# First band of a graph-attention kernel: first chunk in two halves of rows, late rows loaded between units, preparation steps moved

**Profiler page.** The page is one execution under the profiler, slowest core; times in us unless marked ns, Lnnn a source line. Parts: engine busy times, 40 slices in busy tenths (PEclk is TensorE's granted clock), DMA queues, the critical chain, the costliest instruction groups (busy, mean ns, idle before and its releaser), DMA issues.

```text
span 1014.0 us, 21306 instructions
## 1 busy us (share of the span) xinstructions
PE 956.4 (94%) x8432; PEld 952.1 (94%) x8432; DVE 842.2 (83%) x833; ACT 529.2 (52%) x363; POOL 52.4 (5%) x138
## 2 busy tenths in 40 slices
PE   4649879999999999999999999999999999999996
PEld 4649879999999999999999999999999999999996
DVE  5737767989888998889888998889888898889885
ACT  4546655465445645455545654556455654546420
POOL 3613220000000000000000000000000000000000
PEclk9869999999999999999999999999999999999998
DMA  9999999999999999999999999999999999999800
GB/s 264 290 286 270 213 212 253 264 309 295 353 283 293 269 318 331 297 291 272 354 299 290 268 322 327 294 295 265 352 298 302 259 324 329 294 294 276 246 0 24
DMA packets 276946, 280.73 MB, mean 277 GB/s; under 512 B 9697, under 2 KB 272033, under 8 KB 276897
## 3 DMA queue, kind: packets, MB, share of 16 engines
q1 hardware_dynamic: 140816, 144.53, 53.8%
q10 hardware_dynamic: 136080, 135.58, 49.9%
HBM read 275.84 MB, written 4.23 MB: 276 GB/s over the span
## 4 chain that ended last, share of the span: by engine, by line
PE 90%; SPq 4%; DMA 3%; issue 2%; DVE 1%; ACT 0%; ACTq 0%
PE ps L1003 88%; DMA raw<-in_adj 3%; SPq L184 2%; SPq L193 1%; PE ps L975 1%; PE ps L965 0%; PE ps L1012 0%; DVE big L826 0%; DVE big L837 0%; DVE obuf L840 0%; ACT gate L444 0%; SPq L214 0%; DVE big L834 0%; SPq L204 0%; ACT big L409 0%
## 5 line engine op out<-in xcount | busy, mean ns | idle before, releaser
L1003 PE MATMUL ps<-wh,weights 128*128 (+1 forms) x8192 | 923.4, 276 | 8.0 <-DVE weights L724 8.0
L1003 PEld LDWEIGHTS ps<-wh,weights 128*128 128x128 f32 x8192 | 921.3, 193 | 9.0 <-issue 6.8
L724 DVE SCALAR_TENSOR_TENSOR weights<-big,beta 128x1024 f32<-128x1024 f32 x512 | 646.4, 1275 | 128.8 <-PE ps L1003 126.9
L444 ACT ACTIVATE gate<-raw 128x4096 uint8<-128x4096 int32 x126 | 456.5, 3623 | 405.9 <-DVE big L708 386.4
L708 DVE STREAM_TRANSPOSE big<-gate 128x1024 int32<-128x1024 int32 x127 | 157.1, 1237 | 4.1 <-ACT gate L444 3.9
L975 PE MATMUL ps<-wext,big 128*128 128x130 f32 x128 | 19.7, 308 | 12.3 <-issue 11.6
L975 PEld LDWEIGHTS ps<-wext,big 128*128 128x128 f32 x128 | 17.8, 217 | 13.7 <-issue 13.7
L471 ACT ACTIVATE big<-ps,rden 128x128 f32<-128x128 f32 x56 | 23.1, 412 | 12.2 <-issue 12.2
L671 DVE TENSOR_TENSOR wh<-ps,wh 128x512 f32<-128x512 f32 x16 | 10.8, 674 | 15.3 <-ACT beta L421 15.3
L472 ACT ACTIVATE big<-ps,rden 128x128 f32<-128x128 f32 x56 | 23.4, 418 | 0.0
L965 PE MATMUL ps<-identf,obuf 128*128 128x128 f32 x32 | 6.5, 349 | 16.1 <-ACT obuf L401 15.7
(11 more groups left out here) (92 smaller groups left out, 113.7 us busy)
## 6 DMA issues: line engine op xcount, KB each, us to landing
raw<-in_adj ACTq DMA_DIRECT2D x256, 512.0 KB, 10.8
raw<-in_adj SPq DMA_DIRECT2D x256, 512.0 KB, 10.8
out_x<-obuf SPq DMA_DIRECT2D x28, 128.0 KB, 10.7
xs<-in_x SPq DMA_DIRECT2D x24, 128.0 KB, 11.5
big<-r_rows SPq DMA_DIRECT2D x6, 512.0 KB, 14.0
xs<-in_x ACTq DMA_DIRECT2D x8, 128.0 KB, 4.6
out_x<-obuf SPq DMA_DIRECT2D x4, 64.0 KB, 1.7
out_x<-obuf ACTq DMA_DIRECT2D x4, 64.0 KB, 2.0
```

The costliest lines, as they stand in the source:

```text
L444: nc.scalar.activation(gate[:, u % GATE_SLOTS, :, :], raw[:, u % RAW_SLOTS, :, :], ACT.Sign)\
L724: nc.vector.scalar_tensor_tensor(weights[:, v % WT_SLOTS, :], rbc[:, half, :], beta[:, bass.ds(jt, 1)], turned_bytes[:, chunk, v // QUAD, ...
L1003: ins = nc.tensor.matmul(acc[half][:, t // BANK_TILES, t % BANK_TILES, 0:FD], weights[:, u % WT_SLOTS, t * P:(t + 1) * P], moving, start=s ...
```

**Starting point.**

| what | value |
|---|---|
| median of three runs | 1016.66 us (1013.93 to 1019.99) |
| the profiled execution | 1015.67 us, its span 1014.0 us |
| PE busy | 956.4 us (94% of the span) |
| DVE busy | 842.2 us (83%) |
| ACT busy | 529.2 us (52%) |
| POOL busy | 52.4 us (5%) |
| DMA | 280.73 MB, mean 277 GB/s |

**Task.**

```python
h = max(layernorm(x), 0)
Wh = h @ W
s1, s2 = Wh @ a1, Wh @ a2
e = leaky_relu(s1[:, None] + s2[None, :], 0.2)
attention = softmax(where(adj > 0, e, -9e15), axis=1)
out = x + elu(attention @ Wh)
```

**Modification.** It has three parts, all in band 0.

1. **First chunk in two halves of rows.** The eight steps of chunk 0 are done twice: first for the 512 rows of unit 0 (`weigh_half`, 4 matmuls a step), then for those of unit 1 (`weigh_other_half`). The separate treatment of unit 1's first words goes; unit 1 gets an ordinary gate and turn.
2. **Loads.** Three chunks of x instead of four are issued before the units, by both queues. Chunks 3 to 7 are issued by SP alone, one after each even unit 0, 2, 4, 6, 8. ACT issues its half of unit 1 after its first `normalise`, not at the start.
3. **Places.** `z_of_products` makes the first `zcol` from PSUM, ahead of `take_products`; `turn_z(0)` goes ahead of `turn(2)`; POOL takes `normalise(1, 0)` from ACT; the statistics, seeds, turns, relus, products, factors and takes of groups 4 to 15 move to other steps.

The core of the diff:

```diff
 sync:
-            for k in range(1, EARLY + AHEAD):
+            for k in range(1, EARLY + 1):
                 for group in (0, 1):
                     load_x(sp, k, group)
             for u in range(RAW_SLOTS):
                 load_unit(sp, 0, u, (0, 1))
-                if u >= AHEAD:
-                    for group in range(4):
-                        load_x(sp, EARLY + u, group)
-            for k in range(EARLY + RAW_SLOTS, CHUNKS):
-                for group in range(4):
-                    load_x(sp, k, group)
+                if u % 2 == 0:
+                    load_rows(EARLY + 1 + u // 2)
...
                 for u in range(RAW_SLOTS, UNITS):
                     sp.wait_ge(gate_ready, u - RAW_SLOTS + 1)
                     load_unit(sp, 0, u, (0, 1))
+                    if u % 2 == 0 and EARLY + 1 + u // 2 < CHUNKS:
+                        load_rows(EARLY + 1 + u // 2)
 scalar:
-            for k in range(EARLY + AHEAD):
+            for k in range(EARLY + 1):
                 for group in (2, 3):
                     load_x(act, k, group)
-            for u in range(2):
-                load_unit(act, 0, u, (2, 3))
+            load_unit(act, 0, 0, (2, 3))
...
             normalise(0, 0)
+            load_unit(act, 0, 1, (2, 3))
             deviations(1)
             relu(0)
             relu(1)
-            normalise(1, 0)
...
-                    first_words(0, 0, first_gates)
+                    first_words()
                     load_ahead(0)
+                    exp_rows(0)
                     relu(2)
                     relu(3)
-                    exp_rows(0)
...
-                    for u in range(2, UNITS):
+                    for u in range(1, UNITS):
                         form_gates(0, u)
                         if u < UNITS - 1:
                             load_ahead(u)
...
-                        if u % 2 == 0 and u >= 6:
-                            relu(2 * n)
-                        if u % 2 == 1 and u >= 7:
+                        if u >= 9 and u % 2 == 1:
+                            source_factors(2 * n)
+                            source_factors(2 * n + 1)
+                        if 7 <= u < UNITS - 1 and u % 2 == 1:
+                            relu(2 * n + 2)
+                        if u >= 8 and u % 2 == 0:
                             relu(2 * n + 1)
-                        if u % 2 == 0 and u >= 6:
-                            source_factors(2 * n - 2)
-                            source_factors(2 * n - 1)
-                        if u % 2 == 0 and 4 <= u <= 12:
+                        if 8 <= u < UNITS - 2 and u % 2 == 0:
                             normalise(n + 1, 0)
                             normalise(n + 1, 1)
 vector:
+                def first_chunk():
+                    dve.wait_ge(r_ready, 1)
+                    dve.wait_ge(turned_ready, 1)
+                    for v in range(STEPS):
+                        weigh_half(v)
+                        if v == 1:
+                            statistics(3, 0)
+                        if v == 3:
+                            statistics(3, 1)
+                    turn_ahead(1)
+                    dve.wait_ge(turned_ready, 2)
+                    for v in range(STEPS):
+                        weigh_other_half(v)
+                        if v == 1:
+                            seeds(3)
+                        if v in (2, 3):
+                            take_products(v)
+                        if v == 3:
+                            z_of_tiles(TILES, TILES, 4)
+                        if v in (4, 6):
+                            statistics(4, v // 2 - 2)
+                        if v == 5:
+                            turn_ahead(2)
+                    turn_ahead(3)
...
+                            if c == 1 and v in (1, 2):
+                                take_products(v + 3)
+                            if c >= 2 and c + 1 < CHUNKS and v in (5, 6):
+                                take_products(2 * c + v - 3)
 tensor:
+                    for v in range(STEPS):
+                        if v == 2:
+                            products(2)
+                        if v == 4:
+                            products(3)
+                        if v == 6:
+                            turn(4)
+                        multiply_half(v, 0, half_ready, half_used)
+                    for v in range(STEPS):
+                        if v == 1:
+                            turn(5)
+                        if v == 6:
+                            products(4)
+                            products(5)
+                        multiply_half(v, 1, weights_ready, weights_used)
...
+                            if u == 1 and n < CHUNKS:
+                                turn(2 * n)
+                            if u == 5 and n < CHUNKS:
+                                turn(2 * n + 1)
+                            if (c, u) == (1, 3):
+                                pe.wait_ge(wh_ready, 6)
                                 turn_z(1)
+                            if (c, u) == (1, 7):
                                 pe.wait_ge(r_ready, 2)
-                                products(4)
-                                products(5)
-                            if u == 7 and EARLY < n < CHUNKS:
-                                products(2 * n)
-                                products(2 * n + 1)
+                                products(6)
+                                products(7)
+                            if 3 <= c < CHUNKS - 1 and u == 2:
+                                products(2 * c + 2)
+                                products(2 * c + 3)
```

**Effect.** Change in run time: -3.1%.

The changed kernel takes 985.16 us (median of four runs, 983.03 to 987.64) against 1015.29 in the same set: ratio 0.969, 95% interval 0.9667 to 0.9713, so 3.1% faster. The forecast was 985; that it lies 0.2 us from the median is luck, as the four runs spread over 4.6 us. The profiled execution took 983.03 us, its span 981.4; that of before had 1014.0. The difference of the spans is 32.6 us; the prediction's sum was 31.1.

The account below looks back on a forecast made before the run. PE was taken to bound the kernel, with all gain in band 0: its end moves from 200.5 to 50.7 + 2 + 116.7 = 169.4 us, 31.1 off 1015.67, so 984.6, said as 985; range 976 to 1003.

Parts of the forecast that it names:

- The loads: Band 0: SP's queue at 0.172 MB/us, with 6.10 MB up to unit 3, brings unit 3 at 44.6 us.
- The first chunk: Band 0, chunk 0: PE starts at about 25 us, ends about 44.5; unit 3 lets chunk 1 start at 50.7.
- The cover: Band 0: room of chunk 0's work under unit 3's load before chunk 1, 4 us on DVE and 6 on PE.
- From chunk 1 on: Band 0, chunks 1 to 7: PE bounds with 116.7 us of work, ending band 0 at 169.4 us.
- The slow clock: Start of chunk 1: PE runs slow after idling from 44.5 to 50.7 us, costing 2 us.
- The moved steps at no cost: Band 0: moved products, relus, factors, seeds and statistics were costed at nothing.
- The 15.7 us wait: Kernel before, band 0: PE idle 15.69 us until 65.14 for chunk 3's normalised rows, behind unit 4's gate on ACT.
- The product waits: Rival: PE's 3.33 us waits for products stay in five chunks of band 0, 16.7 in all: 1001 us; chance 0.15.
- the pool: Rival: the DMA queues act as one pool at 0.284 MB/us, loads up to unit 3 at 39.0: 977 us; chance 0.08.
- half clock through chunk 0: Rival: PE runs chunk 0 at half clock, each half 19.2 us, ending at 63.4: 995 us; chance 0.10.
- no gain: Rival: band 0 stays paced at 213 GB/s, 19.7 us a chunk: 1019 us; chance 0.06.
- lost lead: Rival: bands 1 to 7 lose the loads' lead, a band taking 121.8 us instead of 114.85: 1033 us; chance 0.06.

Follow-up runs that it names:

- Experiment 6: Changed kernel with ACT's halves of units 1 and 2 issued earlier and ACT loading three units ahead instead of two: 983.77 us, ratio 0.9687.
- experiment 9: Experiment 6 with ACT also loading groups 2 and 3 of chunks 3 to 7 of x, SP only groups 0 and 1: 980.1 us, ratio 0.9632.
- experiment 11: Changed kernel with chunk 5 of x ahead of unit 3 on SP's queue instead of behind unit 4: 986.76 us, ratio 0.9699.
- experiment 8: Changed kernel with the relu of each odd group from 9 on behind the odd unit's gate instead of ahead: 992.15 us, ratio 0.9769.
- experiment 1: Changed kernel with the loads of the kernel before: 988.07 us, ratio 0.9728.
- experiment 7: Changed kernel with the first chunk whole and the loads of before, leaving only the places: 988.76 us, ratio 0.9736.
- experiment 2: Kernel before with only the loads of the change: 1011.7 us, ratio 0.9942.

**Why the prediction was right.**

**What bounds, and where the gain lies.** Right: bands 1 to 7 are as before, and 32.5 of the 32.6 us are band 0's.

**The loads.** The bytes of SP's queue at 0.172 MB/us gave unit 3 at 44.6 (44.68), 5 at 60.5 (60.14), 7 at 75.7 (75.07), 9 at 91 (89.78). That this queue was the one to count was chosen, not shown. Counted by packets, SP's queue passed its half of unit 3 at 42.3 us in the changed kernel and ACT's at 42.8, so the match to 0.1 us is in part luck. Experiment 6 took ACT's half out of the way (33.4) with no effect, with SP's at 42.8; experiments 9 and 11 moved SP's bytes and unit 3 with them. The Trainium skill (DMA: Bandwidth & Descriptors, Issuing engines are not separate DMA queues) says that issuing from several engines only saves the time to issue; experiments 6 and 9, with the same bytes in all and `add_mean` 3.1 us apart, do not agree with it.

**The first chunk.** The order was right, sizes were short. PE began at 26.40, not 25. The sum had put `z_of_products` at nothing and `exp_rows` where it was; but DVE's first `zcol` now stands behind DVE's share of unit 0's first words (20.36 to 21.59), so `exp_rows` ended at 24.9 and not 24.1, and PE's first multiply waits for `relu(3)`, which now stands behind `exp_rows` and ended at 26.3. The half weights took 0.74 us in the second half (0.70 in the sum) and PE's first entries ran at half rate. DVE's turn of unit 1 began at 34.49, 2.1 us after the gate's end: it stands behind all eight half weights, and the last of these waited for PE to free a slot of `weights`. So PE ended chunk 0 at 47.7, not 44.5. The cover was 3.3 us on PE and 2.2 on DVE, not 6 and 4; it held.

**From chunk 1 on.** Predicted 50.7 + 2 + 116.7 = 169.4, measured 51.04 to 166.20 + 1.79 = 168.0. The slow clock cost 3.64 - 1.79 = 1.85 us. Then 115.1 us instead of 116.7: products in a row took 1.79 a pair and `turn_z` 0.87, where I had the slower rows 2.02 and 1.34. These are 1.6 us; with 0.15 of the slow clock, and less the 0.34 by which chunk 1 began later, they make the 1.4 us by which the sum was short of the gain.

**The moved steps at no cost.** Right, with less room than it looks: DVE waited 1.82 us for the factors in chunk 3, which the weights in hand took; experiment 8 shows the price, 6.45 us for one relu on the wrong side of one gate.

**What the prediction did not say** is which part gives how much. Alone, the places give 27 us and the loads 4. The 15.7 us wait, which I put next to SP's 12 DMAs of x, is gone with the old loads too (experiments 1 and 7), and in its place PE waits 7.38 and 4.91 us for unit 3. In experiment 2, with the old places, the wait still ends at the normalise behind unit 4's gate. That speaks for the normalise's new place as what removed it; no run moves this one step alone. The places alone gave 27 us, where the three 3.3 us waits and two short ones are 11.6, since they also take that wait.

**The rivals.** The product waits, the pool, half clock through chunk 0, no gain, and lost lead were all not seen. The granted clock was at the lower level, 0.50, from 21.90 to 30.00 us (`turn_z`, two turns and the first multiplies, after 4.11 us in which PE was idle), 0.98 in the rest of chunk 0, and 0.53 in the first entries from 51.04. Two figures of the prediction don't come out of its own terms. The price of no gain counts one chunk too many: six at 19.7 us and the last at 14.9 end at 183.8, or 999 us, which is inside the range. And PE's room over the loads at chunk 5 is 9.8 us, not 5. Neither is part of the sum.

**What to carry to other kernels.**

When an engine works through a list in order, ask of each item what stands ahead of it that waits for a load: moving small work ahead of such waits gave 27 of 33 us here, with the loads in their old order. Count bytes for each DMA queue by itself up to the tile that is waited for, and balance them; 0.52 MB moved to the queue with room was worth 3 us. A head start is worth what the next load leaves uncovered, so test it again after the loads are better.

**What the hardware showed unexpectedly.**

SP's queue nearly kept its pace whatever ACT's did: 6.26 and 6.13 MB by 43 us, with ACT's at 5.01 and 6.36. Where the two met with different packet sizes, they moved 927 and 924 packets but 1.36 and 0.92 MB, so the queue with the smaller packets fell behind in bytes. Why a queue alone gets 0.195 MB/us and beside another still 0.172 was not tried.
